# Feed-forward in two parts: fused rows kept in DRAM, down products over 24 inner chunks

## The diff under test

All 48 gate and up units (24 pairs) now run first. Their fused rows go from two small staging buffers to a DRAM tensor fz, 128 KB a DMA. Then 16 down units follow, in four phases: two halves of the inner dimension (24 chunks each) by two halves of the output columns. A down unit has 12 matmuls a step in place of 6, and there are 16 units in place of 32. Each unit's four token tiles of 768 KB are read from fz, three of them into single buffers, and their sums are made for the next unit on VectorE. Every output tile is added to y by a DMA from SBUF (128 of 256 KB), so each element of y is added to twice. The scratch tensor, its 48 adds of 1 MB, the spills and the refills are gone. Down weights of a phase are loaded during the phase before. Cut to its core:

```diff
-PAIRS = 6
-DOWNS = 8
+NPAIR = 24
+NGU = 2 * NPAIR
+PH = 4
 R0, R1, RF = range(3)
...
+    visits = [(0, (0,), R1), (1, (0, 1), RF), (0, (1,), R1)]
+    visits += [(p, (0, 1), p % 2) for p in range(2, NPAIR)]
+    for p, halves, slot in visits:
+        z = len(sets)
+        sets.append((p, slot))
+        for t in halves:
+            units.append({"z": z, "p": p, "t": t, "first": t == halves[0],
+                          "last": t == halves[-1]})
+    for v in range(4 * PH):
+        units.append({"v": v, "ph": v // 4, "u": v % 4})
...
-    ysc = dram("ysc", [T, D], F32, "Internal")
-    ssp = dram("ssp", [8, 128, 8, 512], BF16, "Internal")
+    fz = dram("fz", [2, 4, 4, 128, 12, 2, 128], BF16, "Internal")
     gbs = dram("gbs", [128, D], F32, "Internal")
...
     wos = sb("wos", [128, 4, 16, 512], BF16, O_H)
-    fuse = sb("fuse", [128, 12, 2048], BF16, O_H)
...
+    f21 = sb("f21", [128, 12, 2, 128], BF16, P_E + 6144)
+    f22 = [sb("f220", [128, 12, 2, 128], BF16, P_E + 12288),
+           sb("f221", [128, 12, 2, 128], BF16, O_A + 24576)]
+    f12 = sb("f12", [128, 12, 2, 128], BF16, P_E + 18432)
+    sf2 = sb("sf2", [128, 12, 2, 128], BF16, P_E + 24576)
+    sf3 = sb("sf3", [128, 12, 2, 128], BF16, O_Q + 12288)
+    sf4 = sb("sf4", [128, 12, 2, 128], BF16, O_A + 57344)
+    gb = sb("gb", [128, 4, 512], F32, P_TL)
+    yt_all = [sb("yt0", [128, 4, 512], F32, O_H), sb("yt1", [128, 2, 512], F32, O_H + 61440),
...
+        def store_fused(n):
+            m = 2 * UNITS[n]["p"]
+            kh, k, c = m // 24, m % 24 // 12, m % 12
+            for tt in range(2):
+                u = 2 * UNITS[n]["t"] + tt
+                e.wait_ge(fu, 4 * n + 3 + tt)
+                for t in range(2):
+                    e.dma_start(fz[kh, u, 2 * k + t, :, c:c + 2, :, :]
+                                .rearrange("p c g n -> p (c g n)"),
+                                fst[n % 2][:, tt, t, :, :, :]
+                                .rearrange("p c g n -> p (c g n)")
+                                ).then_inc(d_fs[n % 2], 16)
...
         e.wait_ge(dt_mm, done("wo", 63))
         load_ds(0)
-        e.wait_ge(wp_mm, 14 * 2)
...
-        e.wait_ge(d_gs, 64)
-        e.wait_ge(d_sp, 128)
-        for b in range(NBLK):
-            n0 = first_down(b)
-            e.wait_ge(wp_mm, 14 * (n0 - 2))
-            load_gb(0)
-            e.wait_ge(wp_mm, step_done(n0 - 2, "u6"))
-            load_gb(1)
-            e.wait_ge(wp_mm, step_done(n0 - 1, "u3"))
-            load_gb(2)
-            e.wait_ge(wp_mm, step_done(n0 - 1, "u4"))
-            load_gb(3)
-            if b + 1 == NBLK:
...
+        for n in range(NGU):
+            if n in GB_ROW:
+                s = GB_ROW.index(n)
+                e.wait_ge(gb_ok, s + 1)
+                e.dma_start(gbs[:, s * 512:(s + 1) * 512], grow[:, :]).then_inc(d_gs, 16)
+                if s < 3:
+                    load_ds(s + 1)
+            if n == NGU - 1:
+                e.wait_ge(wp_mm, 14 * n)
+                e.wait_ge(d_fs[0], 64 * 12)
+                e.wait_ge(d_fs[1], 64 * 12)
+                for q in (1, 3, 0, 2):
+                    load_f(0, q)
+                e.wait_ge(d_gs, 64)
+                e.wait_ge(wp_mm, step_done(n, "u6"))
+                e.dma_start(gb[:, :, :], gbs.rearrange("p (a b) -> p a b", a=4)
+                            ).then_inc(d_gb, 16)
+            store_fused(n)
+        for v in range(4 * PH - 1):
+            n = NGU + v
+            e.wait_ge(wp_mm, 14 * n)
+            if v + 1 == 8:
+                e.wait_ge(d_fs[0], 64 * 24)
+                e.wait_ge(d_fs[1], 64 * 24)
+            load_f(v + 1, 3)
+            e.wait_ge(wp_mm, step_done(n, "u1"))
+            e.wait_ge(s_ok[1], v + 1)
+            load_f(v + 1, 0)
+            e.wait_ge(wp_mm, step_done(n, "u5"))
+            load_f(v + 1, 1)
+            e.wait_ge(wp_mm, step_done(n, "u2"))
+            e.wait_ge(s_ok[3], v + 1)
+            load_f(v + 1, 2)
+            e.wait_ge(d_yl[i], 16 * 4 * PH)
...
+        def dr_piece(ph, j):
+            k, c = j // 2, j % 2 * 6
+            e.dma_start(dr[ph % 2][k][:, c:c + 6, :], dw[ph, k, :, c:c + 6, :]
+                        ).then_inc(d_dr[ph % 2][k], 16)
...
-        def add_block(b, c):
-            e.dma_start(yout[128 * c:128 * (c + 1), :], ysc[128 * c:128 * (c + 1), :],
-                        accum_op=ALU.add, max_dma_last_dim=8192).then_inc(d_ya, 16)
...
+        def add_tile(v, i):
+            n = NGU + v
+            group, count = TILE_FREE[i]
+            e.wait_ge(fg if group == "g" else fu, 4 * n + count)
+            tok, col = tile_place(v // 4, v % 4, i)
+            e.dma_start(yout[tok:tok + 128, col:col + 512], yt[i],
+                        accum_op=ALU.add).then_inc(d_yl[i], 16)
...
-        e.wait_ge(d_sp, 128)
+        for p in range(6, NPAIR):
+            e.wait_ge(wp_mm, 14 * (2 * p - 2))
+            load_gu(p)
+            if p >= 16 and p < 20:
+                dr_piece(0, p - 16)
         x1_landed(e)
-        for b in range(NBLK):
...
+        for v in range(4 * PH):
+            ph, u = v // 4, v % 4
+            e.wait_ge(wp_mm, 14 * (NGU + 4 * ph))
+            if ph + 1 < PH:
+                for j in ((0, 1), (2,), (3,), ())[u]:
+                    dr_piece(ph + 1, j)
+            for i in range(8):
+                add_tile(v, i)
...
+            def summed(k):
+                return [td[(k - ph) % 5][:, c, :] for c in range(12)]
+            def td_ready(k):
+                e.wait_ge(t_ok[k], 4 * (ph + 1))
+            a22 = f22[v % 2]
+            e.wait_ge(d_dr[slot][0], count)
+            e.wait_ge(d_f11, 16 * (v + 1))
+            product(0, tokens(f11, 0), part(0, 0), True, False)
+            e.wait_ge(s_ok[0], v + 1)
+            product(3, tokens(f21, 0), summed(0), True, True)
+            product(4, tokens(f11, 1), part(0, 0), True, False)
+            product(7, tokens(f21, 1), summed(0), True, True)
+            e.wait_ge(s_ok[1], v + 1)
+            product(1, tokens(sf2, 0), summed(1), False, False)
+            e.wait_ge(d_dr[slot][1], count)
+            e.wait_ge(d_f12, 16 * (v + 1))
+            product(0, tokens(f12, 0), part(1, 0), False, True)
+            product(5, tokens(sf2, 1), summed(1), False, False)
+            product(4, tokens(f12, 1), part(1, 0), False, True)
+            e.wait_ge(s_ok[2], v + 1)
+            product(2, tokens(sf3, 0), summed(2), False, False)
+            e.wait_ge(s_ok[3], v + 1)
+            product(1, tokens(sf4, 0), part(1, 1), False, True)
+            product(6, tokens(sf3, 1), summed(2), False, False)
+            product(5, tokens(sf4, 1), part(1, 1), False, True)
+            e.wait_ge(d_f22[v % 2], 16 * (v // 2 + 1))
+            product(2, tokens(a22, 0), summed(3), False, True)
+            product(6, tokens(a22, 1), summed(3), False, True)
+            (down if "v" in unit else gate_up)(n, **unit)
...
+            if k == 0 and n >= 2:
+                e.wait_ge(d_fs[n % 2], 64 * (n // 2))
...
+                    e.wait_ge(gb_mm, 4)
+                    e.wait_ge(d_gs, 64)
+                ins = e.tensor_tensor(t[0], b12, b11, ALU.subtract)
+            elif k == 1:
+                e.wait_ge(wp_mm, step_done(n - 1, "u5") if ph else 14 * (n - 1))
+                e.wait_ge(t_ok[0], 4 * ph + j + 1)
+                ins = e.tensor_tensor(t[1], b22, t[0], ALU.subtract)
+            elif k == 2:
+                e.wait_ge(wp_mm, step_done(n - 1, "u6" if ph else "u2"))
+                ins = e.tensor_tensor(t[2], b22, b12, ALU.subtract)
...
+        def token_sum(v, i):
+            n = NGU + v
+            a11, a21, a12, a22 = (a[:, :, :, :] for a in (f11, f21, f12, f22[v % 2]))
+            two, three, four_ = (a[:, :, :, :] for a in (sf2, sf3, sf4))
+            if i == 0:
+                e.wait_ge(d_f21, 16 * (v + 1))
+                e.wait_ge(d_f22[v % 2], 16 * (v // 2 + 1))
+                ins = e.tensor_tensor(a21, a21, a22, ALU.add)
+            elif i == 1:
+                e.wait_ge(d_f11, 16 * (v + 1))
+                e.wait_ge(s_ok[0], v + 1)
+                e.wait_ge(wp_mm, step_done(n - 1, "u6") if v else 14 * (n - 1))
+                ins = e.tensor_tensor(two, a21, a11, ALU.subtract)
+            elif i == 2:
+                e.wait_ge(s_ok[1], v + 1)
+                e.wait_ge(wp_mm, step_done(n - 1, "u7") if v else 14 * (n - 1))
+                ins = e.tensor_tensor(three, a22, two, ALU.subtract)
...
+            if v == 0:
+                e.wait_ge(d_gb, 16)
+                e.wait_ge(d_fs[0], 64 * 24)
+                e.wait_ge(d_fs[1], 64 * 24)
+            else:
+                e.wait_ge(d_yl[i], 16 * v)
+            e.tensor_tensor(yt[i], bank(TILE_BANK[i]), gb[:, 2 * (ph % 2) + TILE_SLAB[i], :],
+                            ALU.mult).then_inc(fg if TILES[i][2] == "g" else fu, 1)
...
+        def down(n, v, ph, u):
+            more = v + 1 < 4 * PH
+            if u == 0:
+                for j in range(4):
```

(308 more changed lines are left out.)

161 lines of the change are left out of this document (15 added, 146 removed).

## The program it belongs to

```python
h = _layernorm(x) * (1 + ca) + sa
x = x + ga * local_attention(h, Wq, Wk, Wv, Wo)
h = _layernorm(x) * (1 + cb) + sb
# gate_w, up_w: 2048 x 6144, down_w: 6144 x 2048, each rounded to fp8 (e4m3)
fuse = silu((h @ gate_w) * gate_scale) * ((h @ up_w) * up_scale)
x = x + gb * ((fuse @ down_w) * down_scale)
```

## The kernel as it stood

| what | value |
|---|---|
| time, median of 3 runs (lowest to highest) | 2795.35 us (2794.65 to 2806.18) |
| the profiled execution: its time, its span on the slowest core | 2804.43 us, 2802.9 us |
| spans of the eight cores | 2770.3 to 2802.9 us |
| TensorE busy over the span | 2620.1 us, 93% |
| VectorE, ScalarE busy | 1666.4 us, 883.3 us |
| chain that ended last: matmuls of line 941 / DMA of gu from uw | 51% / 10% |
| 1 MB adds from scratch to y, 48, from issue to landing | 55.5 us (median) |
| refills of token sums, 18 of 1 MB, from issue to landing | 17.7 us (median) |
| software queue, share of 16 engines over the span | 54.7% |

### One profiled run, no edit

One profiled execution on the slowest core, in us unless ns is written; L12 is line 12 of the kernel. 1 busy time (PEld: TensorE's weight loads), 2 busy tenths in 40 slices (PEclk: granted clock), 3 DMA queues, 4 the chain that ended last, 5 costly groups with the idle time before them and its releaser, 6 DMA issues.

```text
span 2802.9 us, 44520 instructions; the slowest of 8 cores (2770.3 to 2802.9 us)
## 1 busy us (share of the span) xinstructions
PE 2620.1 (93%) x14884; PEld 1268.5 (45%) x14884; DVE 1666.4 (59%) x2675; ACT 883.3 (32%) x1638; POOL 221.1 (8%) x316
## 2 busy tenths in 40 slices
PE   1699999999999999999999889999979999998998
PEld 1354555555444444444444334444434444443443
DVE  2445877778766777647743246754434774324674
ACT  1222767777423332222122222122212212221211
POOL 0002000000000000000010000000100000100133
PEclk9999999999999999999999999999989999999999
DMA  9975453339433585635669996577998556999698
GB/s 183 204 153 95 69 84 61 62 61 151 121 151 147 118 175 77 82 34 120 151 155 97 98 101 74 142 166 118 100 102 83 118 142 162 96 95 106 64 127 114
DMA packets 87627, 319.71 MB, mean 114 GB/s; under 512 B 10096, under 2 KB 10224, under 8 KB 66544
## 3 DMA queue, kind: packets, MB, share of 16 engines
q0 software_dynamic: 44496, 176.28, 54.7%
q1 hardware_dynamic: 42912, 140.59, 15.7%
HBM read 408.15 MB, written 143.65 MB: 197 GB/s over the span
## 4 chain that ended last, share of the span: by engine, by line
PE 77%; DMA 12%; issue 3%; another core or an unknown queue 3%; DVE 3%; ACT 1%; POOL 0%; DVEq 0%; SPq 0%; POOLq 0%; ACTq 0%
PE PSf L941 51%; DMA gu<-uw 10%; PE PSf L834 8%; PE PSf L825 7%; PE PSf L922 2%; PE PSf L907 2%; PE PSf L809 2%; PE PSf L885 2%; PE PSf L800 1%; ACT s_p L1855 1%; PE PSf L728 1%; PE PSf L759 1%; DMA y<-yt_lo 1%; PE PSf L895 0%
## 5 line engine op out<-in xcount | busy, mean ns | idle before, releaser
L941 PE MATMUL PSf<-s,tw 128*128 128x512 bf16 x1536 | 364.7, 380 | 0.0
L941 PE MATMUL PSf<-h2b,gu 128*128 128x512 bf16 x1536 | 362.8, 379 | 0.0
L941 PE MATMUL PSf<-h2b,tw 128*128 128x512 bf16 x1536 | 355.3, 379 | 3.0 <-DVE h2b L1389 3.0
L1905 ACT ACTIVATE sy<-PSf,gsus 128x512 bf16<-128x512 f32 x192 | 130.5, 687 | 522.2 <-DVE PSf L1450 254.9
L1444 DVE TENSOR_TENSOR PSf<-PSf,p5s 128x512 f32<-128x512 f32 x160 | 111.5, 698 | 300.4 <-ACT PSf L1891 299.8
L1875 ACT COPY PSf<-PSf 128x512 f32<-128x512 f32 x160 | 91.2, 570 | 509.8 <-PE PSf L941 509.8
L941 PE MATMUL PSf<-s,gu 128*128 128x512 bf16 x768 | 189.2, 391 | 55.7 <-DVE PSf L1444 55.7
L941 PEld LDWEIGHTS PSf<-s,tw 128*128 128x128 bf16 x1536 | 151.1, 98 | 184.0 <-issue 4.8
L941 PEld LDWEIGHTS PSf<-h2b,tw 128*128 128x128 bf16 x1536 | 150.1, 98 | 183.5 <-issue 3.5
L941 PEld LDWEIGHTS PSf<-h2b,gu 128*128 128x128 fp8e4 x1536 | 150.3, 98 | 181.2
L834 PE MATMUL PSf<-wos,at 128*128 128x512 bf16 x1024 | 226.1, 379 | 0.0
(11 more groups left out here) (142 smaller groups left out, 3460.0 us busy)
## 6 DMA issues: line engine op xcount, KB each, us to landing
y<-ysc POOLq DMA_DIRECT2D x48, 1024.0 KB, 55.5
wb<-wmod POOLq DMA_DIRECT2D x12, 2048.0 KB, 16.4
ysc<-yt_lo SPq DMA_DIRECT2D x96, 256.0 KB, 3.3
ysc<-yt_hi SPq DMA_DIRECT2D x96, 256.0 KB, 5.0
s<-ssp SPq DMA_DIRECT2D x18, 1024.0 KB, 17.7
xs<-x SPq DMA_DIRECT2D x16, 1024.0 KB, 11.2
x1c<-x SPq DMA_DIRECT2D x16, 1024.0 KB, 5.9
y<-x1c SPq DMA_DIRECT2D x16, 1024.0 KB, 3.9
```

The costliest lines, as they stand in the source:

```text
L941: mm = e.matmul(bank(b), w[kc], act[kc], start=(begin and kc == 0), stop=(end and kc == last), skip_group_check=True)
L1905: e.activation(sy[:, k, :], bank(bk), AF.Silu, bias=0.0, scale=gsus[:, m:m + 1]).then_inc(fg, 1)
```

## Measured

New time over old: 1.0071, so slower.

| | before | after |
|---|---|---|
| time, median of 13 runs each | 2801.05 us | 2832.38 us |
| ratio after to before, 95% interval | | 1.0071 (1.0046 to 1.0095) |
| spans of the cores in the profiled execution | 2770.3 to 2802.9 us | 2798.5 to 2830.7 us |

The kernel became slower by 0.7%. The ratio stands for 20 us. The two profiled executions, which are worked through here, lie further apart, 27.8 us by their spans.

The account below looks back on a forecast made before the run. The prediction took TensorE to set the feed-forward stage's time. It summed 2795 - 60 (thin stretches) - 3 (smaller gaps) + 10 (token-tile waits) = 2742 us, range 2720 to 2782 us.

Parts of the forecast that it names:

- TensorE sets the time and the matmuls stay the same: Feed-forward stage: TensorE is busy throughout undisturbed stretches; matmuls stay 5,376 for gate and up, 2,688 for down.
- 60 us and a few more come back in the gate and up part, because the 1 MB adds leave the queue: After the first three blocks: 278 missing matmuls, about 60 us, return without 1 MB blocks ahead of loads; smaller gaps 3.
- The down stage nearly fills the DMA engines: Down units: 36 us each, with 17 us of adds, 9 us of weights and 9 us of token loads.
- the weights and the token loads at 9 us a unit each: Down units' DMA traffic: weights put at 9 us a unit over three phases, token loads at 9 us.
- I charge 10 us for waits on single-buffered token tiles: Down units: waits on token tiles held in single buffers were taken to add 10 us.
- the adds' landing against a unit's length: Down units: each add to y has a unit's time to land, against 5.8 to 8.1 us before.
- The strongest way to the other side: Down units: late token loads hold VectorE ahead of corrections; 16 units lose 6 us or more, about 2830 us; slower 0.08.

## Afterwards

### Why the prediction was wrong

**The main cause.** The kernel got slower because its 16 down units lost 95.5 us to nine waits of TensorE and the low clock after them, while the gate and up part gained 68.3 us. The waits come from VectorE's order: it stood on a late token tile of the next unit (768 KB of fused rows, read from DRAM) ahead of a correction (an addition in PSUM) that TensorE needed for the 13th of the 14 steps of the present one. With only VectorE's four token sums moved behind the corrections, the same work took 2755.57 us, 0.984 of the kernel before, and the loss in the down units fell to 8 us.

**TensorE sets the time and the matmuls stay the same: held.** The work was neither less nor slower; the matmuls missing from the thin stretches of either kernel, at 0.2155 us each, explain the difference of the two profiled spans to within 0.6 us.

**60 us and a few more come back in the gate and up part, because the 1 MB adds leave the queue: held.** It was 68.3 us. The reason held too: with the 1 MB adds of the kernel before cut to an eighth, and its scratch stores and refills kept, all waits of TensorE after 1200 us went and the time fell from about 2791 to 2739 and 2744 us.

**The down stage nearly fills the DMA engines: held.** Their share was 0.91 to 1.02 in the stretches from 2200 to 2700 us. The prediction put the weights and the token loads at 9 us a unit each without a row. For the token loads it fits: with the adds cut to an eighth their queue took 25.2% of 550 us for 61 tiles, about 9 us for four. No run gives the weights' part.

**"I charge 10 us for waits on single-buffered token tiles": this step failed.** It measured 95.5 us: 72.3 us of waits and 23.2 us around them. The prediction held the adds' landing against a unit's length and found room; for the token tiles it worked out no room at all and charged 10 us. The adds did land in time, in about 10 us. The token tiles had far less than a unit's length. The tile that VectorE sums first is issued when the 4th of 14 steps is done; the correction is needed before the 13th. At 12 x 0.2155 = 2.59 us a step that is 8 x 2.59 = 20.7 us, and VectorE has 4.9 us of work between the tile and the end of the correction (two sums of 1.75 us, two tile operations of 0.7 us), which leaves 15.8 us. In the nine units the tile took 19 to 30.5 us; the worst gives 30.5 - 15.8 = 14.7 us, and the longest wait in the trace is 14.8 us. All nine together took 213.6 us, which gives 213.6 - 9 x 15.8 = 71.4 us, against 72.3 us of waits. In the last phase tiles landed in 7.9 us, and nothing was lost. The Trainium skill's page "DMA: Bandwidth & Descriptors", under "Issuing engines are not separate DMA queues", says that transfers started by SyncE and by GpSimd run on the same 16 engines and interleave. The traces agree: token tiles, on SyncE's queue, landed in a median of 15.0 us beside full weights and adds on GpSimd's, and in 5.6 us once only the adds were cut to an eighth.

**The strongest way to the other side named this mechanism,** VectorE standing on token tiles ahead of the corrections, with about 2830 us, and was given too small a chance (0.08 for slower). That its time came so near was luck: its count was off (nine units, not sixteen), its size as well (95.5 / 9 = 10.6 us each, not 6), and the two errors cancel, 16 x 6 = 96 us. The nine units are those in which a weight piece is issued. For most of the waits, weights and adds were both needed: with the adds cut to an eighth, three short waits were left; with the weights of two phases cut to a sixth, one of the six in the phases so relieved.

What stays open is how much of the tiles' lateness is the order inside the queues and how much is plain traffic. Smaller or otherwise spaced weight pieces weren't tried.

### What to carry to other kernels

When a transfer feeds an operation in an in-order engine, its slack doesn't end where its own consumer needs the result but at the first thing behind that operation that another engine waits for. Work out this slack from the issue point and hold it against the landing time under the new traffic, for each kind of transfer. Place sums made for the next unit behind everything that the present unit still needs: here that order alone took the ratio to the kernel before from 1.0071 to 0.9843, some 64 us of 2800.

### What the runs showed of the hardware

Stops cost more than their own length. The nine waits add up to 72.3 us, but the down units lost 95.5 us. After the wait that ended at 2353.76 us, the next 60 matmuls took until 2369.30 us, 15.5 us in place of 60 x 0.2155 = 12.9 us; nine times these 2.6 us is about the 23.2 us that the waits leave unexplained. The granted clock of the stretch 2500 to 2600 us was 0.88, of the last phase 1.00, and the longest matmul took 634 ns where the median is 379 ns (shortest, median and longest):

```profile
L891 PE MATMUL PSf<-td,f x736: 376/379/634, 2145.7 to 2818.4; 128*128 128x512 bf16 x184
```

The Trainium skill's page "TensorE: Matmul & The Clock Gate", under "What's actually happening", gives the two levels as 1.2 and 2.4 GHz, with idling as what lowers the clock. The trace agrees in that the clock was at its full level, 1.00, in the stretches from 1600 to 2100 us and in the last phase, where TensorE never waited.

DMA engines at their full share don't by themselves make a transfer late: in the last phase the DMA share was 0.99 and token tiles landed in 7.9 us; in the three phases before, at 0.91 to 1.02 from 2200 us on, in a median of 15.0 us, and up to 30.5 us. The busy share didn't tell the two apart; the landing times did.
